# A vision tower on one core: identity products sized hole by hole on TensorE, and expert tiles taken in pairs

## The edit

The tables of identity products become one table, with an entry for each of 49 places, some of them inside a phase; the products are still 128x128. Expert tiles go in pairs on TensorE and VectorE, and ScalarE makes the gated biases of both tiles of a pair before it waits for `fc1`, in four buffers. The list of phases is given once for each engine; the four lists are alike and equal to the old one.

```diff
-XBUFS, XTS, YBUFS, HTS = 8, 4, 4, 4
+XBUFS, XTS, YBUFS, HTS, BBUFS = 8, 4, 4, 4, 4
-IDLE_T = {("B", 1): 11, ("D", 1): 8, ("F", 1): 25, ("G", 1): 9, ("H", 0): 10, ("H", 1): 12}
-IDLE_R = 19
-IDLE_O = {("B", 0): 12, ("C", 0): 12, ("C", 1): 15, ("G", 1): 14}
-IDLE_CUM, IDLE_SLOT, IDLE_ROWS = 9, 6, 24
+IDLE = {('A', 'T', 0): 6, ('A', 'M', 0): 7, ('A', 'M', 0, 1): 3, ('A', 'O', 0): 6, ('A', 'Z', 0): 1, ('A', 'O', 1): 18, ('A', 'Z', 1): 1, ('A', 'P', 1): 1, ('B', 'T', 1): 15, ('B', 'H', 0, 1): 1, ('B', 'H', 1, 1): 11, ('B', 'F', 1): 5, ('B', 'O', 0): 26, ('B', 'Z', 0): 3, ('B', 'P', 0): 1, ('C', 'T', 0): 10, ('C', 'R', 0): 17, ('C', 'S', 0): 1, ('C', 'T', 1): 16, ('C', 'O', 0): 18, ('C', 'R', 1): 20, ('C', 'P', 0): 2, ('D', 'T', 0): 23, ('C', 'O', 1): 25, ('C', 'Z', 1): 1, ('C', 'P', 1): 1, ('D', 'T', 1): 32, ('D', 'Z', 0): 3, ('D', 'O', 1): 2, ('D2', 'T', 0): 4, ('D2', 'T', 1): 4, ('E', 'F', 0): 1, ('E', 'S', 0): 2, ('E', 'T', 1): 6, ('E', 'P', 0): 1, ('E', 'O', 1): 4, ('E', 'Z', 1): 3, ('F', 'T', 1): 29, ('G', 'T', 0): 3, ('G', 'T', 1): 15, ('G', 'S', 1): 5, ('G', 'O', 1): 22, ('H', 'T', 0): 9, ('H', 'G', 0): 2, ('H', 'C', 0): 12, ('H', 'T', 1): 30, ('H', 'G', 1): 1, ('H', 'C', 1): 11, ('rows',): 8}
...
+        tiles = [range(j, min(j + 2, TILES)) for j in range(0, TILES, 2)]
-        b1cur = sb("expert_b1", [128, 2, MT])
+        b1cur = sb("expert_b1", [128, BBUFS, MT])
...
-            def keep_busy(j, n):
-                b, k = where[j]
-                if k:
+            def keep_busy(key, j):
+                n, (b, k) = IDLE.get(key, 0), where[j]
+                if n and k:
                     pe.wait_ge(bank_read[b], k)
                 for _ in range(n):
                     mm(PS[b][:, 0:128], ident, ident, start=True, stop=True)
...
+                if n != "tok" and phase_jobs(n, ph, q):
+                    keep_busy((n, ph, q), phase_jobs(n, ph, q)[0])
...
-            for j in range(TILES):
-                b = j % 2
...
+            def weigh_b2(j):
+                if j >= BBUFS:
+                    act.wait_ge(y_ready, j - BBUFS + 1)
...
+                sc.activation(b2g[:, j % BBUFS], second, ACT.Copy, scale=gate).then_inc(b2_ready, 1)
+            for now in tiles:
+                for j in now:
+                    weigh_b2(j)
+                for j in now:
...
+                    act.wait_ge(fc1_done, MT * (j + 1))
+                    for m in range(MT):
+                        sc.activation(hT[j % HTS][:, m], PS[2 * (j % 2) + m % 2][:, TILE * (m // 2):TILE * (m // 2) + TILE], ACT.Gelu,
+                                      bias=bias[:, m:m + 1]).then_inc(gelu_done, 1)
...
-            for _ in range(IDLE_ROWS):
+            for _ in range(IDLE.get(("rows",), 0)):
                 mm(PS[6][:, 0:128], ident, ident, start=True, stop=True)
-            tiles = [range(j, j + 1) for j in range(TILES)]
```

More of the change, by code:

```diff
@@ L117, with schedule @@
           + [("H", p) for p in ("T", "G", "C")])
[L121 to L127, removed]
+ORDER_PE = ("0100001010110110101011001000010101010101001010011011011100101001101101010101100100101010011011011010100101010110010111")
+ORDER_DVE = ("0100001010110110101011001000010101010101001010011011011100101001101101010101100100101010011011011010100101010110010111")
+ORDER_ACT = ("0100001010110110101011001000010101010101001010011011011100101001101101010101100100101010011011011010100101010110010111")
+ORDER_POOL = ("0100001010110110101011001000010101010101001010011011011100101001101101010101100100101010011011011010100101010110010111")
+def schedule(order):
+    steps, at = [], [0, 0]
+    for q in map(int, order):
+        steps.append(PHASES[at[q]] + (q,))
+        at[q] += 1
+    assert at == [len(PHASES)] * 2
+    assert [q for n, p, q in steps if (n, p) == ("H", "C")] == [0, 1]
+    return steps
+PE_STEPS, DVE_STEPS, ACT_STEPS, POOL_STEPS = map(schedule, (ORDER_PE, ORDER_DVE, ORDER_ACT, ORDER_POOL))
 NEXT_LN = {("tok", "P"): "A", ("A", "P"): "B", ("B", "P"): "C", ("C", "P"): "D", ("D", "P"): "D2", ("D2", "P"): "E",
@@ L187, in job_order @@
 def job_order():
-    jobs = [j for step in SCHEDULE for j in phase_jobs(*step)]
+    jobs = [j for step in PE_STEPS for j in phase_jobs(*step)]
     return jobs + [("count",)]
@@ L315, in build_tower @@
         entry = vflat[:, 0:PAIRS * TOPK * 3 * COLS].rearrange("p (x w c) -> p x w c", w=3, c=COLS)
-        b2g = vflat[:, PAIRS * TOPK * 3 * COLS:PAIRS * TOPK * 3 * COLS + 2 * D].rearrange("p (b d) -> p b d", d=D)
+        b2g = vflat[:, PAIRS * TOPK * 3 * COLS:PAIRS * TOPK * 3 * COLS + BBUFS * D].rearrange("p (b d) -> p b d", d=D)
         b2w = oT_raw
@@ L409, in build_tower @@
         load_all = {n: 64 * len(segs) for n, segs in LOADS}
[L411 to L417, removed]
@@ L418, in build_tower, with steps, norms_by @@
-        var_ready = Signal(sem("var_ready"), lns)
-        rstd_ready = Signal(sem("rstd_ready"), lns)
+        def steps(order, *which):
+            return [(n, q) for n, ph, q in order if (n, ph) in which]
+        def norms_by(order):
+            return [e for n, ph, q in order for e in ([(NEXT_LN[n, ph], q)] if (n, ph) in NEXT_LN else [("Cqk", q)] if ph == "K" else [])]
+        norms = [(n, q) for n, ph, q in ACT_STEPS if ph == "T" or n == "G2"]
+        g_done = Signal(sem("g_done"), [c for _, q in steps(DVE_STEPS, ("G2", "P")) for c in (2 * q, 2 * q + 1)])
@@ L420, in build_tower @@
+        var_ready = Signal(sem("var_ready"), norms_by(DVE_STEPS))
+        rstd_ready = Signal(sem("rstd_ready"), norms_by(POOL_STEPS))
         xn_ready = Signal(sem("xn_ready"), norms)
-        h_plus = Signal(sem("h_plus"), steps(*[(n, "T") for n in "ABCDEFG"]))
-        h_plus_d = Signal(sem("h_plus_d"), [q for _, q in steps(("D", "P"))])
-        smax = [(n, q, x) for n, q in steps(*[(n, "S") for n in "BDG"]) for x in range(SB)]
+        h_plus = Signal(sem("h_plus"), steps(POOL_STEPS, *[(n, "T") for n in "ABCDEFG"]))
@@ L424, in build_tower, with column @@
+        h_plus_d = Signal(sem("h_plus_d"), [q for _, q in steps(POOL_STEPS, ("D", "P"))])
+        smax = [(n, q, x) for n, q in steps(ACT_STEPS, *[(n, "S") for n in "BDG"]) for x in range(SB)]
         exp_ready = Signal(sem("exp_ready"), smax)
[L425 to L428, removed]
+        def column(order, ph):
+            return [p for _, q in steps(order, ("C", ph)) for p in range(P8 * q, P8 * q + P8)]
@@ L429, in build_tower @@
+        col_exp = Signal(sem("col_exp"), column(ACT_STEPS, "X"))
+        et_ready = Signal(sem("et_ready"), column(DVE_STEPS, "N"))
+        elu_exp = Signal(sem("elu_exp"), [e for _, q in steps(ACT_STEPS, ("A", "F")) for e in [("q", q, f) for f in range(2)]
                                           + [("k", p) for p in range(P8 * q, P8 * q + P8)]])
-        kqn_ready = Signal(sem("kqn_ready"), [q for _, q in steps(("C", "R"))])
+        kqn_ready = Signal(sem("kqn_ready"), [q for _, q in steps(DVE_STEPS, ("C", "R"))])
@@ L436, in build_tower @@
         hid_mixed = sem("hid_mixed")
[L438 to L441, removed]
+        gates = (("B", "G"), ("H", "G"))
+        gate_sub = Signal(sem("gate_sub"), steps(DVE_STEPS, *gates))
+        gate_exp = Signal(sem("gate_exp"), steps(ACT_STEPS, *gates))
+        disp_ready = Signal(sem("disp_ready"), steps(DVE_STEPS, *gates))
+        picked_ready = Signal(sem("picked_ready"), [q for _, q in steps(DVE_STEPS, ("H", "G"))])
         wconv = sem("w8_converted")
-        nq_ready = Signal(sem("nq_ready"), [(q, s) for _, q in steps(("F", "T")) for s in range(2)])
+        nq_ready = Signal(sem("nq_ready"), [(q, s) for _, q in steps(DVE_STEPS, ("F", "T")) for s in range(2)])
         dve_chain = sem("dve_chain")
@@ L446, in build_tower @@
         pool_chain = sem("pool_chain")
-        octs = [q for _, q in steps(("H", "C"))]
-        picked_ready = Signal(sem("picked_ready"), octs)
+        octs = range(2)
         spots_ready = Signal(sem("spots_ready"), octs)
@@ L700, in mix_small @@
                 pool.wait_ge(mixed, 5)
-            for n, ph, q in SCHEDULE:
+            for n, ph, q in POOL_STEPS:
                 a = slice(P8 * q, P8 * q + P8)
@@ L844, in _ @@
             act.wait_ge(loaded["consts"], 16)
-            for n, ph, q in SCHEDULE:
+            for n, ph, q in ACT_STEPS:
                 ps = range(P8 * q, P8 * q + P8)
@@ L950, in _ @@
             act.wait_ge(*evacuated(("table",)))
-            for j in range(TILES):
-                b = j % 2
+            def weigh_b2(j):
+                if j >= BBUFS:
+                    act.wait_ge(y_ready, j - BBUFS + 1)
                 if j < NE:
-                    bias, second, gate = prm("b1")[:, MT * j:MT * j + MT], b2w[:, D * j:D * j + D], slot_gate[:, DEEP * j:DEEP * j + 1]
+                    second, gate = b2w[:, D * j:D * j + D], slot_gate[:, DEEP * j:DEEP * j + 1]
                 else:
@@ L959, in _ @@
                     e = act.value_load(tile_of[0:1, 0, j - NE:j - NE + 1], min_val=0, max_val=NE - 1)
```

(48 more changed lines are left out.)

## What the kernel has to compute

```python
h = tokens(x) + pos                                   # "tok"
h = h + linear_attention(ln(h))                       # A: elu(q)+1, elu(k)+1, kv = k^T v
h = h + softmax_attention(ln(h), lora_experts=8)      # B: top 2 of 8 LoRA experts in qkv
h = h + column_softmax_attention(ln(h)) + ln(h)       # C: layer norm of q and k, softmax over queries
h = h + two_branch_block(ln(h))                       # D, D2: attention and GELU MLP, half the images each
h = h + poly_attention(ln(h))                         # E: relu(1 + s + s*s/2), normalised
h = h + int8_matmul(round(ln(h) / 0.02)) + bias       # F
h = h + layernorm(n + softmax_attention(n))           # G, G2, with n = ln(h)
# H: mixture of experts, f32
gates = softmax(n @ Wr + br); top_g, top_i = top_k(gates, 2)
for e in range(8):
    y = gelu(n @ W1[e] + b1[e]) @ W2[e] + b2[e]       # 192 -> 768 -> 192
    out += sum(top_g * (top_i == e)) * y
```

## Where the time went without the edit

| | |
|---|---|
| median of three runs | 562.6 us |
| profiled execution | 563.57 us, span 561.5 us |
| mean granted TensorE clock | 0.854 |
| PE busy | 456.1 us (81%) |
| DVE, ACT, POOL busy | 283.1, 173.7, 122.4 us |
| chain that ended last | PE 56%, DVE 25%, ACT 7%, issue 4% |
| identity products (L1553) | 54.9 us busy, 380 passes |

### Its profile

The page is one execution under the profiler, slowest core; times in us unless marked ns, Lnnn a source line. Parts: engine busy times, 40 slices in busy tenths (PEclk is TensorE's granted clock), DMA queues, the critical chain, the costliest instruction groups (busy, mean ns, idle before and its releaser), DMA issues.

```text
span 561.5 us, 11274 instructions
## 1 busy us (share of the span) xinstructions
PE 456.1 (81%) x4406; PEld 398.6 (71%) x4406; DVE 283.1 (50%) x862; ACT 173.7 (31%) x460; POOL 122.4 (22%) x169
## 2 busy tenths in 40 slices
PE   5869497867887877769898979778979698999990
PEld 4836485756775866758787768667778697999990
DVE  2455645474347745372814474665886752222211
ACT  0222112240243125142343742124433112445440
POOL 7111520000213111030103120242011227542221
PEclk9978659897797797687978999687987769999996
DMA  8546000000006000000000043010147213898003
GB/s 320 124 122 163 0 2 2 2 1 1 1 1 185 7 1 0 1 2 3 1 1 0 2 149 106 1 57 1 36 125 214 65 34 88 269 315 273 22 21 111
DMA packets 26318, 39.73 MB, mean 71 GB/s; under 512 B 5612, under 2 KB 17916, under 8 KB 26268
## 3 DMA queue, kind: packets, MB, share of 16 engines
q1 hardware_dynamic: 24348, 34.99, 20.9%
q0 software_dynamic: 1632, 3.34, 2.1%
q10 hardware_dynamic: 288, 0.70, 0.3%
HBM read 35.43 MB, written 3.59 MB: 69 GB/s over the span
## 4 chain that ended last, share of the span: by engine, by line
PE 56%; DVE 25%; ACT 7%; issue 4%; POOL 2%; DMA 2%; another core or an unknown queue 2%; POOLq 0%; SPq 0%; DVEq 0%; ACTq 0%
PE bank L1670 6%; PE bank L1647 6%; PE bank L1600 5%; PE bank L1892 5%; PE bank L1553 4%; PE bank L1683 3%; PE bank L1562 3%; PE bank L1904 3%; DVE stats L1000 3%; DVE scores L1076 3%; ACT xn L797 3%; DVE score_max L1075 2%; PE bank L1605 2%; PE bank L1875 2%
## 5 line engine op out<-in xcount | busy, mean ns | idle before, releaser
L658 POOL TENSOR_TENSOR rstd<-rstd_tmp,minus_half 101x4 f32<-101x4 f32 x20 | 20.3, 1016 | 264.7 <-DVE rstd_tmp L1010 264.7
L1553 PE MATMUL bank<-constants 128*128 128x128 f32 x380 | 54.9, 310 | 0.5 <-DVE scores L1076 0.5
L1553 PEld LDWEIGHTS bank<-constants 128*128 128x128 f32 x380 | 51.8, 221 | 2.7 <-issue 1.8
L1892 PE MATMUL bank<-vblk,et 101*64 101x34 f32 (+1 forms) x960 | 37.4, 238 | 12.0 <-ACT et L925 7.2
L797 ACT ACTIVATE xn<-h,minus_mean_rstd,rstd 101x192 f32<-101x192 f32 x64 | 29.9, 552 | 55.1 <-POOL minus_mean_rstd L665 55.1
L1892 PEld LDWEIGHTS bank<-vblk,et 101*64 101x64 f32 (+1 forms) x960 | 36.2, 145 | 14.3 <-issue 11.0
L1875 PE MATMUL bank<-packing,scores 101*101 101x101 f32 x240 | 31.4, 302 | 1.5 <-DVE vblk L1064 1.5
L1875 PEld LDWEIGHTS bank<-packing,scores 101*101 101x101 f32 x240 | 30.0, 216 | 3.0 <-issue 3.0
L1600 PE MATMUL bank<-weights,nT 128*101 128x192 f32 (+2 forms) x128 | 31.1, 386 | 0.0
L1562 PE MATMUL bank<-constants,x_y 101*128 101x101 f32 x72 | 12.8, 319 | 21.4 <-ACT x_y L803 11.4
L1600 PEld LDWEIGHTS bank<-weights,nT 128*101 128x101 f32 x128 | 20.8, 186 | 8.3 <-issue 7.8
(11 more groups left out here) (343 smaller groups left out, 1000.8 us busy)
## 6 DMA issues: line engine op xcount, KB each, us to landing
weights<-in_w SPq DMA_DIRECT2D x7, 576.0 KB, 6.7
weights<-in_w SPq DMA_DIRECT2D x7, 384.0 KB
scores<-in_patches SPq DMA_DIRECT2D x4, 606.0 KB, 7.0
scores<-in_w SPq DMA_DIRECT2D x4, 576.0 KB, 6.0
weights<-in_wpack SPq DMA_DIRECT2D x12, 144.0 KB, 3.2
scores<-in_w SPq DMA_DIRECT2D x4, 384.0 KB
weights<-in_w SPq DMA_DIRECT2D x14, 96.0 KB
weights<-in_wpack SPq DMA_DIRECT2D x6, 216.0 KB, 3.1
```

Of the source, the lines that this page charges most:

```text
L658: link(g.tensor_tensor(rstd[0:ROWS, a], rtmp[0:ROWS, a], mhalf[0:ROWS, a], ALU.pow))
L1553: mm(PS[b][:, 0:128], ident, ident, start=True, stop=True)
L1892: last = mm(ps[GAP * pr:GAP * pr + m, VW * i + gw * g:VW * i + gw * (g + 1)], et[0:ROWS, q, g, at:at + m], vblk[0:ROWS, im, g], start=True ...
```

## Measured

Change in run time: -6.0%.

The changed kernel takes 528.0 us (median of ten runs, 525.3 to 530.2) against 561.6 us for the kernel before (ten runs): a ratio of 0.940, with a 95% interval of 0.937 to 0.943.

A forecast was written before the change was run, and what follows sets the result against it. Until about 460 us a chain across TensorE, VectorE, ScalarE and GpSimd was taken to set the end, then TensorE alone in the expert stage. 562.6 - 22 + 5 = 545.6, so 546 us, range 530 to 561.

The forecast's parts named there:

- 22 us gained by the clock: Ahead of the expert stage: two thirds of the slow stretches go, gaining 22 us of the 33 us possible.
- 5 us given back: Where a block of identity products outlasts its hole, time is lost: 5 us in all.
- half clock costs at most 50 us of real work: From 20 to 460 us, about 100 us of real TensorE work ran at half speed; at most 50 us saved.
- two thirds of the slow stretches go: Before the expert stage, the added products remove two thirds of the half-clock stretches: 22 us gained.
- TensorE holds 65% of the chain of work that ended last, ahead of the expert stage: Before the expert stage, TensorE holds perhaps 65% of the chain, so at most 50 us saved leaves 33 us.
- The rival of long blocks at half clock: Blocks of 15 to 32 products delay the chain at some twenty places by 2 us: about 580 us; slower, chance 0.09.
- 0.23 us each, as forecast: One identity product takes about 0.23 us at full clock; 234 more are 54 us of TensorE.
- the expert stage changes by less than 1 us: Expert stage: pairs and four bias buffers remove no wait; the first pair spares a 0.8 us bubble; zero within 1 us.

## Afterwards

### Why the forecast had the way right and the size wrong

**The main cause.** TensorE's holes in the part before the expert stage let its clock fall to half, and the real work behind them then ran slowly. The new table fills most of these holes to just short of the arrival of the data. Time at half clock there fell from 153.7 to 28.0 us, the mean clock rose from 0.854 to 0.955, and TensorE's work without identity products took 348.5 us instead of 395.6. With the old products put back and the rest of the change kept, the kernel took 564.5 us; with the new products and the expert tiles taken singly again, it took 528.1 us, as the whole change does (528.0). So the products account for the gain within what these runs can tell.

The forecast was 546 us: 22 us gained by the clock and 5 us given back. The mechanism was right; two of the terms behind the 22 us were too small.

**Forecast: half clock costs at most 50 us of real work. Near enough.** Over stretches of 5 us, weighted by how far each clock fell short, 125 us of TensorE's busy time before the change ran at half clock. Of these 17 us were identity products and not 25. That leaves 108 us, so 54 to be had; 47.1 us came (395.6 - 348.5).

**Forecast: two thirds of the slow stretches go. This step failed.** 82% of the half-clock time went (153.7 to 28.0 us), and of the 108 us of real work at half clock 18 us were left. The forecast had no row for the two thirds. With 47.1 us instead of two thirds of 50, and its other terms as they were, it would have come to 562.6 - 31 + 5 = 537 us, still 9 us too slow.

**Forecast: TensorE holds 65% of the chain of work that ended last, ahead of the expert stage. This step failed too.** The span fell by 35.7 us for 47.1 us of TensorE work, a share of 0.76, although TensorE with its products held only 52% of that part of the chain before the change (228 of 441 us). The share of all TensorE's work was the wrong one to take. The work that mattered was that at half clock, and it lay mostly on the chain: 95 of the 108 us before the change and 17 of the 18 us after it, by the same stretches. Half of the difference is 39 us, an estimate, near the 35.6 us by which the expert stage begins earlier.

**Forecast: 5 us are given back by blocks that outlast their holes. Such losses are there, but how much of the time they cost stays open.** 37 of the 48 blocks ahead of the experts have idle time behind them, mostly 0.2 to 1.1 us. Of the other 11, one held its phase up by some 2.4 us, and the time that products spend on the chain ahead of the expert stage rose from 21.8 to 31.0 us. The difference between the 39 us above and the 35.6 us measured would leave 3 us for them; that is an estimate, not a measurement.

**The rival of long blocks at half clock is real in part, but not here.** It was priced at 580 us, on the ground that blocks begin at half clock and take twice their size. With the old entries doubled instead, 398 products in 16 places, the kernel took 566.6 us, and 13 of 15 blocks ran straight into their phase without a wait. But most of those blocks ran at full clock (38 products took 8.75 us, 0.23 us each), and the mean clock rose to 0.904: they outlasted their holes by their number, not by a low clock. In the new table most blocks are kept short of the data, and since the holes ahead of them are filled too, most start at full clock: 23 products took 5.40 us, 0.23 us each, as forecast.

**Forecast: the expert stage changes by less than 1 us. It held, in part by luck.** From the plan of the tiles to the last second product it is 86.9 us after and 87.0 before. Pairs and buffers gained 0.8 us against single tiles with the same products (87.7 us). A slower start, which the forecast did not have, took that back: the stage's first 4 us ran at clock 0.50 instead of 1.00.

### What to carry to other kernels

Where an engine's clock falls in its waits, size filler work hole by hole from the timeline, so that a block ends with a short wait still behind it. Neither the number of products nor their places alone did it. Against the kernel before, 214 products in the old 16 places (with the pairs) made it 1.1% slower and 398 in the same places 1.3% slower; 214 over 38 places made it 1.7% faster and 448 over 49 places 6.0% faster. To price such a change, ask how much of the slow work lies on the chain, and not how much of the chain is TensorE's. TensorE was busier after the change (464.3 us against 456.1) and the kernel faster, so judge filler by the time of the real work, not by busy shares.

### What the runs showed of the hardware that was not expected

Halving the blocks lost most of the gain, 1.7% faster instead of 6.0%, and the mean clock was 0.871 to 0.876 (0.859 in the profiled execution) instead of 0.955. The kernel that both are compared with has 214 products of its own in 16 of the holes, so this isn't the gain over empty holes; no run here has none.

The clock also fell once without a wide hole. In the changed kernel it stood at 0.79 on the mean from 80 to 85 us, though TensorE had been busy 5.00 and 4.11 us in the two stretches before and the longest wait since 67 us was 0.55 us. In stretches of 1 us it is 0.50 from 83 to 86 us, with TensorE busy for all of every stretch from 80 us on. The cause stays open:

```profile
70.00:75.00 5.00, 5.00 (x46) 1.00 0.01 3
75.00:80.00 5.00, 4.11 (x39) 1.00 0.01 2
80.00:85.00 5.00, 5.00 (x33) 0.79 0.01 2
```
